# A graph layer on one core: three places for the adjacency tiles, earlier loads, no loops, a row spread by a matmul

## The chip, the cores and the metric

The kernel runs on one core of one Trainium2 chip. The metric is the device time of one execution in microseconds (us); several executions give a median. Each core has five engines with queues of their own: TensorE (PE; its weight loads are listed as PEld), VectorE (DVE), ScalarE (ACT), GpSimdE (POOL) and SyncE (SP, which here only issues DMAs). Engines wait for each other through semaphores. An engine works its queue in order, so a waiting instruction holds up all behind it.

## The reference, cut to what matters

x is 2048 x 256, adj is 2048 x 2048 with zeros and ones, float32.

```python
type_sum = adj @ x
attn_a = sigmoid(concat([type_sum, x], 1) @ Wa.T + ba)     # attn_b: Wb, bb
h = x @ W_sa
scores = (h @ a_sa[0, :256])[:, None] + (h @ a_sa[0, 256:])[None, :]
e = where(adj != 0, exp(-leaky_relu(scores, 0.01)), 0)
x_a = (e / (e.sum(1, keepdims=True) + 1e-5)) @ h
x_b = adj @ (x @ W_gcnb) + b_gcnb
out = layernorm(x + sigmoid(attn_a * x_a + attn_b * x_b))
```

## The kernel before, in words

All order is written out by hand, engine by engine. The 2048 nodes are 16 tiles of 128 rows, and a float32 product is made of rounded halves (`_hi`) and rests (`_lo`).

**First stage, once per node tile.** PE transposes the tile of x (`transpose_x`), multiplies it by W_gcnb and two gate columns into `acc_g` (`project_g`, six matmuls) and by W_sa and two score columns into `acc_e` (`project_e`, six matmuls). ACT and DVE split the results into `y` and `h`. The score columns are W_sa times the halves of a_sa. For them POOL loads a_sa into all 128 partitions (`a_bcast`, L298), and DVE makes four products with sums (L731), then `w_hi` (L736), for which `project_e(0)` waits (semaphore `small_hi`). `keep_busy` issues matmuls of zeros that nobody reads. After tile 15, the scores (`score_n99`, made by `take_h` of DVE) are transposed on PE (L503 and `spread_sl`, L434), stored to DRAM and loaded back as a row spread over the partitions (`sl_row`), since ACT needs it for the exponentials.

**Second stage, 64 quads.** An output tile is four quads; quad n takes a quarter of the 16 blocks of one row tile of adj. Per quad PE has `multiply_adj` (8 matmuls of `adjT` and `y` into `acc_g`, L464, L467) and `multiply_e` (12 matmuls of `e_hi`, `e_lo` and `h` into `acc_e`, L481, L482, L487); `multiply_adj(n + 1)` stands ahead of `multiply_e(n)`. `acc_g` and `acc_e` have two banks, so `multiply_e` of a tile waits until DVE has taken the tile two before (`z_ready`, counted up by `add_attention`, L822).

A row tile of adj goes through three buffers. POOL loads it as bf16 (`load_adj`, L310) into one of 2 places of `adj_in`; SP turns it by a DMA transpose (`turn_adj`, L267) into one of 2 places of `adj_turned`; ACT (L603, even quads) and DVE (L768, odd quads) copy it as float32 quads into 4 places of `adjT`. DVE masks the exponentials with a quad (`mask_e`, L756), ACT rounds it (`round_e`, L610), DVE takes the rest (`rest_e`, L774).

At step n DVE works on `mask_e(n + 3)`, `rest_e(n + 2)`, perhaps `copy_adjT`, and a part of the previous tile's end: gates, denominators (`make_coef`), `add_bias`, `add_attention`, residual and norm statistics. POOL normalises the row (`normalise`, with `pow` in `deviation`), and SP stores it. In SP's queue the transpose of tile t + 4, the store of tile t and a load of x again (`x_res`, for the residual) follow each other; in POOL's queue the load of tile t + 4 and the normalisation of tile t. The middle of the second stage is a loop of 16 quads on each engine (`Fori`, three turns), where waited values are computed in registers.

Of the kernel before, what the change touches and what calls it, by code (L numbers as in the profile page):

```python
# [5 lines left out]
P = 128  # L29
ALU = mybir.AluOpType  # L30
# [10 lines left out]
def gnn_layer(nc, x, adj, W_sa, a_sa, W_gcnb, b_gcnb, Wa, ba, Wb, bb, out):  # L41
# [9 lines left out]
    BODY_TILES = 2 * GT  # L51
    BODY = BODY_TILES * QPT
    TURNS = TILES // BODY_TILES
    PRO = 4
    PRO_TURNS = TILES // PRO
    FIRST = PRO
    WARM = (7, 1, 1)
    PAIRS = TILES // 2

# [16 lines left out]
    with ExitStack() as ctx:  # L76
# [14 lines left out]
        a_bcast = sb("a_bcast", [P, 2 * D])  # L91
        a_prod = sb("a_prod", [P, 2 * KC, D])
# [3 lines left out]
        xT_hi = sb("xT_hi", [P, PRO, D], F32R)  # L96
        xT_lo = sb("xT_lo", [P, PRO, D], F32R)
# [9 lines left out]
        adj_in = sb("adj_in", [P, 2, N], BF16)  # L107
        adj_turned = sb("adj_turned", [P, 2, TILES, P], BF16)
        expo = sb("expo", [P, 2, TILES, GT * P])
        adjT = sb("adjT", [P, 4, QB * P], F32R)  # L110
        e_full = sb("e_full", [P, 2, QB * P])
        e_hi = sb("e_hi", [P, 4, QB * P], F32R)
        e_lo = sb("e_lo", [P, 4, QB * P], F32R)
        x_res = sb("x_res", [P, 2, D])
        row = sb("row", [P, BODY_TILES, D])
        gates = sb("gates", [P, 2, 4])
        stats = sb("stats", [P, 2, 6])
        moments = sb("moments", [P, 2, 2])
# [7 lines left out]

# [6 lines left out]
        adj_loaded = [sem(f"adj_loaded{i}") for i in range(2)]  # L133
        turn_seen = sem("turn_seen")
        turned = [sem(f"turned{i}") for i in range(2)]
        xres_loaded = [sem(f"xres_loaded{i}") for i in range(2)]
        stored = [sem(f"stored{i}") for i in range(BODY_TILES)]

# [4 lines left out]
        warm_ready = sem("warm_ready")  # L143
        score_w = sem("score_w")
# [31 lines left out]

# [25 lines left out]
        stats_seen = sem("stats_seen")  # L202
        rstd_seen = sem("rstd_seen")
# [3 lines left out]
        x_rows = x.rearrange("(t p) d -> t p d", p=P)  # L207
# [11 lines left out]


        def exists(it, n):
            return not isinstance(it, int) or BODY * it + n < QUADS

        def run_node_tiles(eng, node_tile):

            for s in range(2, TILES - 2):
                node_tile(0, s)

        def run_steps(eng, step, head_step):

            for n in range(QPG):
                head_step(n)
            with eng.Fori(0, TURNS - 1) as it:
                for n in range(QPG, QPG + BODY):
                    step(it, n)
            for n in range(QPG, BODY):
                step(TURNS - 1, n)

        @block.sync
        def _(sp):  # L240
# [9 lines left out]
            for s in range(BODY_TILES):  # L250
                sp.sem_inc(stored[s], LOADED)
# [3 lines left out]
            for s in range(2):  # L255
                nc.sync.dma_start(x_res[:, s], x_rows[s]).then_inc(xres_loaded[s], 16)

            def turn_adj(it, s):


                sp.wait_ge(adj_loaded[s % 2], LOADED * (BODY_TILES // 2) * it + LOADED * (s // 2 + 1))
                sp.sem_inc(turn_seen, 1)
                if not (isinstance(it, int) and BODY_TILES * it + s < 2):
                    for parity in range(2):
                        sp.wait_ge(adjT_ready[parity], BODY // 2 * it + QPT // 2 * (s - 1))
                        sp.sem_inc(turn_seen, 1)
                nc.sync.dma_start_transpose(adj_turned[:, s % 2], adj_in[:, s % 2]).then_inc(turned[s % 2], 16)  # L267

            for s in range(BODY_TILES):
                turn_adj(0, s)  # L270


            def store_row(t, s):
                sp.wait_ge(out_ready, t + 1)
                nc.sync.dma_start(out_rows[t], row[:, s]).then_inc(stored[s], 16)

            def load_x_res(t, s):
                nc.sync.dma_start(x_res[:, s % 2], x_rows[t]).then_inc(xres_loaded[s % 2], 16)

            with sp.Fori(0, TURNS - 1) as it:  # L280
                for s in range(BODY_TILES):
                    turn_adj(it, s + BODY_TILES)
                    store_row(BODY_TILES * it + s, s)
                    load_x_res(BODY_TILES * it + s + 2, s)
            for s in range(BODY_TILES):
                store_row(TILES - BODY_TILES + s, s)
                if s < BODY_TILES - 2:
                    load_x_res(TILES - BODY_TILES + s + 2, s)
            for s in range(BODY_TILES):
                sp.wait_ge(stored[s], LOADED * (TURNS + 1))  # L290

        @block.gpsimd
        def _(pool):
# [12 lines left out]
            def load_adj(it, s):  # L306
                t = BODY_TILES * it + s
# [622 lines left out]
```

## Time and profile before

| | |
|---|---|
| median of 3 runs | 200.33 us (198.52 to 202.04) |
| the profiled execution | 199.98 us, of which the span in the trace is 198.3 us |
| granted TensorE clock, mean over the span | 0.985 of full speed |
| busy: PE, DVE, ACT, POOL | 187.0, 164.5, 142.7, 62.0 us |

The span runs from the first to the last instruction. Matmuls are pipelined: a listed duration (283 ns) holds more than the time from one start to the next (about 120 ns), so the rate is read from starts. The loads of x keep the DMA engines busy early; the first stage ends on PE at 36.80 us, the last matmul at 191.7 us.

### The profile page before, as it was taken

The page shows a single profiled execution, that of the slowest core. Times are in us where ns is not written, and L with a number is a line of the kernel's source. Part 1 is how long each engine was busy: PE and PEld are TensorE (multiplying, and loading weights), DVE is VectorE, ACT ScalarE, POOL GpSimd, SP SyncE. Part 2 cuts the span into 40 slices and gives each one's busy share as a digit, 9 for nine tenths or more (in the row PEclk, how much of TensorE's full clock was granted, in tenths as well). Part 3 has the DMA queues.
Part 4 walks back from the last instruction along what each step waited for, and adds up shares of the span by engine and source line. Part 5 has one row for each costly group of instructions (what it writes and reads, how often), then busy time and mean ns, then how long its engine had stood idle before and what let it go on. Part 6 is the DMA issues. An engine that isn't in the chain of part 4 may idle for free.

```text
span 198.3 us, 4813 instructions
## 1 busy us (share of the span) xinstructions
PE 187.0 (94%) x1519; PEld 184.6 (93%) x1519; DVE 164.5 (83%) x452; ACT 142.7 (72%) x343; POOL 62.0 (31%) x77
## 2 busy tenths in 40 slices
PE   6789999999999999999997999999999999999960
PEld 5589999999999999999996999999999999999960
DVE  0567888979988999978689999998989998999852
ACT  2537999999998778767497878877778877563220
POOL 3310110020004252625134434361616171608251
PEclk9969999999999999999999999999999999999997
DMA  4899991059841639398974396859397949520111
GB/s 167 291 285 186 169 179 31 0 107 235 138 86 23 121 71 165 74 164 129 180 161 80 86 159 145 153 119 166 70 167 150 165 89 185 105 73 2 56 53 53
DMA packets 43630, 24.96 MB, mean 126 GB/s; under 512 B 34568, under 2 KB 41376, under 8 KB 43616
## 3 DMA queue, kind: packets, MB, share of 16 engines
q1 hardware_dynamic: 40512, 14.82, 35.4%
q0 software_dynamic: 2560, 9.45, 26.6%
q10 hardware_dynamic: 544, 0.52, 0.8%
q8 instruction: 7, 0.11, 0.2%
q14 instruction: 7, 0.06, 0.1%
HBM read 22.68 MB, written 2.11 MB: 125 GB/s over the span
## 4 chain that ended last, share of the span: by engine, by line
PE 69%; DVE 11%; DMA 10%; issue 7%; POOL 1%; DVEq 1%; ACT 1%; POOLq 0%; SPq 0%; ACTq 0%
PE acc_e L481 11%; PE acc_e L487 11%; PE acc_e L482 11%; PE acc_g L464 11%; PE acc_g L467 10%; PE acc_e L402 4%; DVE e_lo L774 4%; PE acc_g L402 4%; DMA a_bcast<-in_L_gnn_a_sa_dram 3%; DMA adj_turned<-adj_in 3%; DMA adj_in<-in_adj_dram 3%; PE acc_e L407 2%; PE acc_g L407 2%; PE tr L366 1%; DVE adjT L768 1%
## 5 line engine op out<-in xcount | busy, mean ns | idle before, releaser
L481 PE MATMUL acc_e<-h,e_hi 128*128 128x260 f32 x256 | 63.9, 283 | 1.3 <-DVE row L822 1.3
L464 PE MATMUL acc_g<-y,adjT 128*128 128x260 f32 x256 | 64.6, 283 | 0.0
L482 PE MATMUL acc_e<-h,e_hi 128*128 128x256 f32 x256 | 63.7, 281 | 0.0
L467 PE MATMUL acc_g<-y,adjT 128*128 128x256 f32 x240 | 60.0, 281 | 0.0
L610 ACT CAST e_hi<-e_full 128x512 fp32r<-128x512 f32 x64 | 39.6, 618 | 17.3 <-DVE e_full L756 16.1
L756 DVE SCALAR_TENSOR_TENSOR e_full<-adjT,expo 128x512 f32<-128x512 f32 x64 | 44.3, 694 | 7.8 <-ACT adjT L603 3.9
L592 ACT ACTIVATE expo<-sl_row,score_n 128x256 f32 (+1 forms) x112 | 50.7, 500 | 0.0
L481 PEld LDWEIGHTS acc_e<-h,e_hi 128*128 128x128 f32 x256 | 48.2, 188 | 1.5 <-issue 1.5
L464 PEld LDWEIGHTS acc_g<-y,adjT 128*128 128x128 f32 x256 | 48.2, 188 | 0.0
L482 PEld LDWEIGHTS acc_e<-h,e_hi 128*128 128x128 f32 x256 | 48.2, 188 | 0.0
L774 DVE TENSOR_TENSOR e_lo<-e_full,e_hi 128x512 fp32r<-128x512 f32 x64 | 45.2, 706 | 0.7 <-ACT e_hi L610 0.5
L467 PEld LDWEIGHTS acc_g<-y,adjT 128*128 128x128 f32 x240 | 45.1, 188 | 0.0
L487 PE MATMUL acc_e<-h,e_lo 128*128 128x260 f32 x256 | 41.2, 283 | 0.0
L315 POOL TENSOR_TENSOR rstd<-moments,norm_consts 128x1 f32<-128x1 f32 x16 | 9.0, 560 | 90.9 <-DVE moments L837 90.9
L487 PEld LDWEIGHTS acc_e<-h,e_lo 128*128 128x128 f32 x256 | 34.9, 189 | 0.0
L326 POOL TENSOR_SCALAR row<-row,moments,rstd 128x256 f32<-128x256 f32 x15 | 26.4, 1763 | 3.2 <-POOL rstd L318 3.2
L603 ACT CAST adjT<-adj_turned 128x512 fp32r<-128x512 bf16 x32 | 19.6, 611 | 4.8 <-DMA adj_turned<-adj_in 4.7
L629 ACT ACTIVATE row<-row 128x256 f32<-128x256 f32 x16 | 6.7, 418 | 15.0 <-DVE row L822 15.0
L310 POOL DMA_DIRECT2D adj_in<-in_adj_dram x16 | 9.7, 604 | 16.2 <-DMA adj_turned<-adj_in 13.7
L768 DVE CAST adjT<-adj_turned 128x512 fp32r<-128x512 bf16 x32 | 14.6, 455 | 0.0
L318 POOL TENSOR_TENSOR rstd<-rstd,norm_consts 128x1 f32<-128x1 f32 x16 | 13.4, 838 | 1.3
L687 DVE TENSOR_TENSOR xT_lo<-tr,xT_hi 128x256 fp32r<-128x256 f32 x16 | 6.7, 416 | 4.1 <-ACT xT_hi L531 4.1
(81 smaller groups left out, 222.2 us busy)
## 6 DMA issues: line engine op xcount, KB each, us to landing
adj_in<-in_adj_dram POOLq DMA_DIRECT2D x16, 512.0 KB, 6.7
x_in<-in_x_dram SPq DMA_DIRECT2D x8, 256.0 KB, 6.9
x_res<-in_x_dram SPq DMA_DIRECT2D x16, 128.0 KB, 5.6
out_dram<-row SPq DMA_DIRECT2D x16, 128.0 KB, 1.9
sl_row<-sl_dram POOLq DMA_DIRECT2D x1, 768.0 KB, 4.8
w_raw<-in_L_gnn_W_gcnb_dram ACTq DMA_DIRECT2D x1, 256.0 KB, 4.0
w_raw<-in_L_gnn_W_sa_dram ACTq DMA_DIRECT2D x1, 256.0 KB, 4.2
a_bcast<-in_L_gnn_a_sa_dram POOLq DMA_DIRECT2D x1, 256.0 KB, 6.8
```

The source lines that it names most:

```text
L326: nc.gpsimd.tensor_scalar(row[:, s], row[:, s], moments[:, slot, 0:1], rstd[:, slot], ALU.subtract, ALU.mult).then_inc(out_ready, 1)
L464: last = nc.tensor.matmul(ps_g[:, 0:D + 4], blk, y[:, j, HI_PASS], start=(j == 0), stop=(j == TILES - 1))
L467: last = nc.tensor.matmul(ps_g[:, FEAT], blk, y[:, j, LO_PASS], start=False, stop=False, skip_group_check=True)
L481: nc.tensor.matmul(ps_e[:, 0:D + 4], blk, h[:, j, HI_PASS], start=(j == 0), stop=False)
L482: nc.tensor.matmul(ps_e[:, FEAT], blk, h[:, j, LO_PASS], start=False, stop=False, skip_group_check=True)
L487: last = nc.tensor.matmul(ps_e[:, 0:D + 4], e_lo[:, n % 4, b * P:(b + 1) * P], h[:, j, HI_PASS], start=False, stop=(j == TILES - 1))
L592: last = nc.scalar.activation(expo[:, grp % 2, j], sl_row[:, bass.ds(start, GT * P)], ACT.Exp, bias=score_n99[:, j, 1:2])
L603: nc.scalar.copy(adjT[:, n % 4].rearrange("p (b i) -> p b i", b=QB), adj_turned[:, tile % 2, q * QB:(q + 1) * QB]).then_inc(adjT_ready[0], 1)
L610: nc.scalar.copy(e_hi[:, n % 4], e_full[:, n % 2]).then_inc(e_hi_ready, 1)
L756: nc.vector.scalar_tensor_tensor(out=e_full[:, n % 2].rearrange("p (b i) -> p b i", b=QB), in0=adjT[:, n % 4].bitcast(F32).rearrange("p (b ...
L768: nc.vector.tensor_copy(adjT[:, n % 4].rearrange("p (b i) -> p b i", b=QB), adj_turned[:, tile % 2, q * QB:(q + 1) * QB]).then_inc(adjT_re ...
L774: nc.vector.tensor_tensor(e_lo[:, n % 4], e_full[:, n % 2], e_hi[:, n % 4].bitcast(F32), ALU.subtract).then_inc(e_lo_ready, 1)
```

## The change

`adj_in` and `adj_turned` get three places, `adjT` six. POOL issues the loads of tiles 0 to 5 ahead of all else in the second stage and then load t + 6 ahead of `normalise(t)`; SP issues transposes 0 to 5 first and then, after each store t, transpose t + 6. The quads are copied up to five steps ahead. All loops are written out, so waits are on constants and the register instructions are gone. The residual is read from `x_in`, which stays in place, and the loads into `x_res` are gone; the split tiles of x use places of `e_hi` and `e_lo` to make room. On DVE the end of the previous tile moves forward: `invert_den` and `make_gates` into the step of its first quad (k == 0), coefficient, `add_bias` and `add_attention` from k == 2 and 3 to k == 1, and the residual to k == 3 of the same tile. ACT has `scale_g` at k == 1 and `tanh_z` at k == 2. a_sa is loaded as one row by SP (fourth in its queue), and PE multiplies it by a row of ones into `acc_e[1]` (`spread_a`), from which DVE makes its products. Two more `keep_busy` matmuls stand ahead of `project_e(0)`. The transposes of the scores stand one `multiply_adj` earlier.

```diff
-    WARM = (7, 1, 1)
+    ADJ_IN, ADJ_TURNED, ADJ_T = 3, 3, 6
+    WARM = (7, 1, 1, 2)
...
+            nc.sync.dma_start(a_row[:], a_sa).then_inc(a_in, 16)
             for n in range(1, PAIRS):
                 nc.sync.dma_start(x_in[:, n], x_pairs[n]).then_inc(x_loaded[n], 16)
...
+            for t in range(2 * ADJ_TURNED):
+                turn_adj(t)
+            for t in range(TILES):
+                store_row(t)
+                if t + 2 * ADJ_TURNED < TILES:
+                    turn_adj(t + 2 * ADJ_TURNED)
...
-            nc.gpsimd.dma_start(a_bcast[:], a_sa[0].partition_broadcast(P)).then_inc(a_in, 16)
+            nc.gpsimd.memset(ones_row[:], 1.0).then_inc(ones_ready, 1)
...
+            for t in range(LAST):
+                if t + 2 * ADJ_IN < TILES:
+                    load_adj(t + 2 * ADJ_IN)
+                normalise(t)
...
                 if t == 0:
+                    spread_a()
                     pe.wait_ge(w_gcnb_lo, 1)
...
+            def spread_a():
+                pe.wait_ge(a_in, LOADED)
+                pe.wait_ge(ones_ready, 1)
+                nc.tensor.matmul(acc_e[1][:], ones_row[:], a_row[:], start=True, stop=True).then_inc(a_spread, 1)
...
+            keep_busy(WARM[3])
+            project_e(0)
...
-            multiply_adj(0, 0)
-
-
-            multiply_adj(0, 1)
+            multiply_adj(0)
             pe.wait_ge(h_lo_ready, TILES)
...
-            dve.wait_ge(a_in, LOADED)
+            dve.wait_ge(a_spread, 1)
...
+                if k == 0 and tile > 0:
+                    invert_den(tile - 1)
+                    make_gates(tile - 1)
+                if k == 1 and tile > 0:
+                    make_attention_coef(tile - 1)
+                    add_bias(tile - 1)
+                    add_attention(tile - 1)
+                if k == 3 and tile > 0:
+                    add_residual(tile - 1)
```

PE before, from the projections of tile 1 to those of W_sa (`x_loaded1` is the second pair of x tiles):

```order
L407 MATMUL acc_g<-w_lo,xT_hi 128x260 x2
L366 MATMUL tr<-ident,x_in 128x128 [waits x_loaded1]
L366 MATMUL tr<-ident,x_in 128x128 x3
L402 MATMUL acc_e<-w_hi,xT_hi 128x258 [waits small_hi,w_sa_hi]
L402 MATMUL acc_e<-w_hi,xT_hi 128x258
```

PE now, from the middle of `project_g(0)` to the same place (the halves of x lie in `e_hi` and `e_lo`):

```order
L331 MATMUL acc_g<-w_hi,e_lo 128x260
L327 MATMUL acc_e<-a_row,ones_row 128x512 [waits ones_ready,a_in]
L336 MATMUL acc_g<-w_lo,e_hi 128x260 [waits gate_w_lo,w_gcnb_lo]
L336 MATMUL acc_g<-w_lo,e_hi 128x260
L331 MATMUL acc_g<-w_hi,e_hi 128x260 [waits xT_hi_ready]
L331 MATMUL acc_g<-w_hi,e_hi 128x260
L331 MATMUL acc_g<-w_hi,e_lo 128x260 [waits xT_lo_ready]
L331 MATMUL acc_g<-w_hi,e_lo 128x260
L336 MATMUL acc_g<-w_lo,e_hi 128x260 x2
L291 MATMUL tr<-ident,x_in 128x128 [waits x_loaded1]
L291 MATMUL tr<-ident,x_in 128x128 x3
L342 MATMUL acc_e<-e_hi 128x512 x2
```

The spreading matmul waits for its row inside `project_g(0)`, and two matmuls of zeros fill the place ahead of `project_e(0)`.

PE before, at the seam of the two stages (the whole of `multiply_adj(1)`, then the transposes of the scores):

```order
L464 MATMUL acc_g<-y,adjT 128x260
L467 MATMUL acc_g<-y,adjT 128x256
L464 MATMUL acc_g<-y,adjT 128x260
L467 MATMUL acc_g<-y,adjT 128x256
L464 MATMUL acc_g<-y,adjT 128x260
L467 MATMUL acc_g<-y,adjT 128x256
L464 MATMUL acc_g<-y,adjT 128x260
L467 MATMUL acc_g<-y,adjT 128x256
L503 MATMUL tr<-ident,score_n 16x128
L434 MATMUL tr<-ident,score_n 128x128 x2
```

PE now, the same place (from the last matmuls of the first stage, L336):

```order
L336 MATMUL acc_e<-w_lo,e_hi 128x258 x2
L393 MATMUL acc_g<-y,adjT 128x260
L396 MATMUL acc_g<-y,adjT 128x256
L393 MATMUL acc_g<-y,adjT 128x260
L396 MATMUL acc_g<-y,adjT 128x256
L393 MATMUL acc_g<-y,adjT 128x260
L396 MATMUL acc_g<-y,adjT 128x256
L393 MATMUL acc_g<-y,adjT 128x260
L396 MATMUL acc_g<-y,adjT 128x256
L429 MATMUL tr<-ident,score_n 16x128
L363 MATMUL tr<-ident,score_n 128x128 x2
```

Between the first stage and the transposes there were 16 matmuls (`multiply_adj` of quads 0 and 1), now there are 8.

## Rows read from the trace of the kernel before

**Rows 1.** Windows: busy us (count) by engine, granted clock, DMA share, GB/s.

```profile
10.00:15.00 5.00, 4.42 (x24) 4.46 (x25) 3.30 (x16) 1.90 (x7) 0.72 (x2) 0.66 1.06 279
...
100.00:110.00 10.00, 8.72 (x73) 8.51 (x72) 9.33 (x24) 8.37 (x20) 3.89 (x4) 1.00 0.60 117
...
120.00:130.00 10.00, 10.00 (x86) 10.00 (x86) 9.35 (x24) 8.43 (x21) 4.36 (x4) 1.00 0.78 149
```

**Rows 2.** Windows of one us, PE only: busy (count), granted clock, DMA share, GB/s.

```profile
9.00:10.00 1.00, 0.28 (x3) 1.00 1.09 381
...
12.00:13.00 1.00, 1.00 (x7) 0.50 0.97 280
```

**Rows 3.** Timeline, first 11 us: start, us, engine, line, operation [idle before].

```profile
1.83 0.25 SPq L245 DMA_DIRECT2D gate_rows<-in_L_gnn_Wb_dram  x1
1.83 0.77 POOL L298 DMA_DIRECT2D a_bcast<-in_L_gnn_a_sa_dram  x1 [0.23 <-issue]
...
5.53 0.13 PEld L422 LDWEIGHTS tr<-ident,gate_rows 8*128 8x128 f32 x1 [0.17 <-DMA gate_rows<-in_L_gnn_Wb_dram]
...
6.54 0.40 PE L402 MATMUL acc_g<-w_hi,xT_lo 128*128 128x260 f32 x2
...
8.63 0.66 PE L366 MATMUL tr<-ident,x_in 128*128 128x128 f32 x4 [0.45 <-DMA x_in<-in_x_dram]
8.76 0.42 DVE L731 CUSTOM_DVE_ANT_0 a_prod<-w_raw,a_bcast 128x256 f32<-128x256 f32 x1 [1.54 <-DMA a_bcast<-in_L_gnn_a_sa_dram]
...
10.57 0.48 PE L402 MATMUL acc_e<-w_hi,xT_hi 128*128 128x258 f32 x2 [1.29 <-DVE w_hi L736]
```

**Rows 4.** Chain that ended last: start, us, engine and line.

```profile
17.34 0.22 PE tr L366 x2
...
19.01 0.22 PE tr L366 x2
...
151.53 0.48 PE acc_e L487 x4
...
153.91 0.48 PE acc_e L487 x4
...
156.34 0.48 PE acc_e L487 x4
```

**Rows 5.** Timeline at the seam, DVE and PE apart.

```profile
38.11 0.48 DVE L695 SCALAR_TENSOR_TENSOR h<-acc_e,node_scale,h 128x256 fp32r<-128x256 f32 x1
...
36.80 0.28 PE L464 MATMUL acc_g<-y,adjT 128*128 128x260 f32 x1
...
37.74 0.29 PE L464 MATMUL acc_g<-y,adjT 128*128 128x260 f32 x1
...
38.69 0.27 PE L503 MATMUL tr<-ident,score_n 128*16 128x128 f32 x1
```

**Rows 6.** Waits: us in total, times, longest us.

```profile
PE acc_e L481 <- DVE row L822: 1.3, 1, 1.3
...
DVE e_full L756 <- ACT adjT L603: 3.9, 5, 1.3
```

**Rows 7.** Timeline of DVE, the same mask (quad 0) of two tiles in a row.

```profile
118.25 0.69 DVE L756 SCALAR_TENSOR_TENSOR e_full<-adjT,expo 128x512 f32<-128x512 f32 x1
...
127.47 0.69 DVE L756 SCALAR_TENSOR_TENSOR e_full<-adjT,expo 128x512 f32<-128x512 f32 x1
```

**Rows 8.** DMA: issues with KB and us to landing; queue of instructions (packets, MB, share).

```profile
q8 instruction: 7, 0.11, 0.2%
...
adj_in<-in_adj_dram POOLq DMA_DIRECT2D x16, 512.0 KB, 6.7
...
adj_turned<-adj_in SPq DMA_TRANSPOSE x16, 4.3
...
sl_dram<-sl_tiles POOLq DMA_DIRECT2D x1, 8.0 KB, 3.7
```

**Rows 9.** Timeline of the end, last DVE instruction.

```profile
195.66 0.41 DVE L902 TENSOR_SCALAR row<-row,moments,rstd 128x256 f32<-128x256 f32 x1 [0.95 <-POOL rstd L318]
```

More of the change, by code:

```diff
@@ L217, in gnn_layer, with node_tiles @@
         block = ctx.enter_context(nc.Block())
[L221 to L237, printed above, removed]
+        def node_tiles():
+            return range(2, TILES - 2)
         @block.sync
@@ L517, in step @@
-            def step(it, n):
-                if exists(it, n + 1):
-                    multiply_adj(it, n + 1)
-                multiply_e(it, n)
-            run_steps(pe, step, head_step)
+            for n in range(QUADS):
+                if QPT <= n + 1 < QUADS:
+                    multiply_adj(n + 1)
+                multiply_e(n)
         @block.scalar
         def _(act):
-            def split_x(it, s):
-                act.wait_ge(xT_tr, PRO * it + s + 1)
-                if not (isinstance(it, int) and PRO * it + s < PRO):
-                    act.wait_ge(proj_g_done, PRO * it + s - PRO + 1)
-                nc.scalar.copy(xT_hi[:, s % PRO], tr[s % PRO][:, 0:D]).then_inc(xT_hi_ready, 1)
@@ L581, in _ @@
-            for s in range(2):
-                scale_node(0, s)
-                take_h(0, s)
-            run_node_tiles(act, node_tile)
-            def exponentiate(it, grp, pair):
-                start = (BODY_TILES * P) * it + GT * P * grp
-                for j in (2 * pair, 2 * pair + 1):
-                    last = nc.scalar.activation(expo[:, grp % 2, j], sl_row[:, bass.ds(start, GT * P)], ACT.Exp,
-                                                bias=score_n99[:, j, 1:2])
-                last.then_inc(expo_ready, 2)
@@ L596, in copy_adjT, with exponentiate @@
-            def copy_adjT(it, n):
+            for t in range(2):
+                take_y(t)
+                split_x(t + 2)
+            for t in range(2):
+                scale_node(t)
+                take_h(t)
+            for t in node_tiles():
+                node_tile(t)
+            def exponentiate(grp, part):
+                each = TILES // QPG
+                for j in range(each * part, each * part + each):
+                    last = nc.scalar.activation(expo[:, grp % 2, j], sl_row[:, GT * P * grp:GT * P * (grp + 1)],
+                                                ACT.Exp, bias=score_n99[:, j, 1:2])
+                last.then_inc(expo_ready, each)
@@ L639, in _, with tanh_z @@
-            take_h(PRO_TURNS - 1, PRO - 1)
+                act.wait_ge(gate_ready, tile + 1)
+                if tile >= ROWS:
+                    act.wait_ge(stored[tile % ROWS], LOADED * (tile // ROWS))
+                nc.scalar.mul(row[:, tile % ROWS], acc_g[slot][:, FEAT], gates[:, slot, 1:2]).then_inc(g_scaled, 1)
+            def tanh_z(tile):
+                act.wait_ge(z_ready, tile + 1)
+                r = row[:, tile % ROWS]
+                nc.scalar.activation(r, r, ACT.Tanh, scale=0.5).then_inc(z_tanh, 1)
@@ L740, in _ @@
                                     ALU.subtract).then_inc(score_w_lo, 1)
[L741 to L749 removed]
+            for t in range(2):
+                take_y(t)
+                split_x(t + 2)
+            for t in range(2):
+                take_h(t)
+            for t in node_tiles():
+                node_tile(t)
@@ L805, in make_coef, with make_attention_coef @@
                 nc.vector.reciprocal(gate[:, 2:3], gate[:, 2:3]).then_inc(den_inv_ready, 1)
+            def make_attention_coef(tile):
+                done, gate = tile + 1, gates[:, tile % 2]
                 dve.wait_ge(den_inv_ready, done)
```

605 lines of the change are left out of this document (265 added, 340 removed).

## The prediction

> **What bounds the kernel now.** I read the windows first, then the chain of waits, then the timeline at the places where the chain leaves PE. The windows say that PE is the bound: it is busy without a break in stretches such as 120 to 130 us, while DVE has 9.35 and ACT 8.43 of 10 [rows 1]. The chain gives PE's pace in the second stage: the last four matmuls of a quad start at 151.53 and 153.91, 2.38 us apart [rows 4], so a tile of four quads takes 9.55 and 64 quads some 153. Nothing in the change touches the number of matmuls, so a gain can only come from time in which PE stands still or runs slowly. There are three such places. (a) PE gets to the first `project_e` at 10.57, after 1.29 idle, because the chain behind `a_bcast` was late: issued at 1.83, its first reader on DVE starts at 8.76 after a wait of 1.54 [rows 3]. (b) After this the granted clock falls from 1.00 to 0.50, that is from 2.4 to 1.2 GHz, for some microseconds [rows 2]; the stretch 10 to 15 us has a mean of 0.66 [rows 1]. What went before the fall is a PE that was busy 0.28 of the microsecond from 9 to 10 [rows 2]. (c) In the stretch 100 to 110 PE is busy 8.72 of 10 [rows 1], and one wait of 1.3 us, for `add_attention` (L822), makes up for it [rows 6]. Behind the last matmul comes a tail (last DVE instruction at 195.66 [rows 9], then a store) that the change leaves alone in its steps.
>
> **The change part by part.** The sum is made against the profiled execution, 199.98 us (span 198.3, so 1.7 lie around it); the median of the three runs is 0.35 above it.
>
> *a_sa by a matmul.* The row is issued fourth on SP, right behind the second gate row (1.83, 0.25 long), which PE had at 5.53 [rows 3]. A row issued some 0.3 later should be there by about 6.0. PE asks for it after the four first matmuls of `project_g(0)`: the last pair starts at 6.54 [rows 3] and takes 0.24, so at 6.78. (A node tile takes 19.01 - 17.34 = 1.67 [rows 4], of which 0.22 are its two transposes, so 12 matmuls take 1.45, or 0.121 each.) The trace has no matmul like `spread_a`. Its 512 columns at the rate of 260 in 0.121 would take 0.24; the float32 transposes take 0.11 for 128 columns [rows 4], which makes 0.44 for 512; I allow twice that, 0.88, as the upper end. The rows nearest in type are the transposes, so I take 0.44. Then DVE can begin near 7.4 (0.2 for the hand-over, an estimate) and not at 8.76, 1.35 earlier. Its four products now read one operand from the PSUM bank. I give 0.05 for each, 0.2 in all, which is the difference between a DVE duration of 0.48 with an accumulator as operand and 0.42 without (L695 [rows 5] against L731 [rows 3]). So `small_hi` comes about 1.15 earlier, near 9.4. PE itself reaches `project_e(0)` thus: 7.22, then 0.24 and 0.72 for the rest of the two `project_g`, then the transposes, which wait for the second pair of x tiles. That came at 8.63 [rows 3]; the new DMA pushes its issue by some 0.3, and the 256 KB of `a_bcast` (128 x 512 float32) no longer share the DMA engines, so I leave it at 8.6 (0.3 either way). Four transposes 0.44, two matmuls of zeros 0.48: 9.5. Thus `project_e(0)` starts at 9.5 where it started at 10.57: **-1.05** (from -1.3 to -0.5).
> The Trainium skill ("FP8 and Floating Point Precision", section TensorE Precision Notes) says that true FP32 takes four passes through the array. By that the spread would be 4 x 0.24 = 0.95 (an estimate from that page and the rate in the rows), DVE's products would start 0.5 later, and the gain would be 0.55; no row here shows such a matmul.
>
> *The clock.* Before the first `project_e` PE then has no gap of more than some tenths, because the spread, the earlier products and the two matmuls of zeros fill what was idle. I expect the fall to go. Its price: from 10.57 [rows 3] to the end of the first stage at 36.80 [rows 5] are 26.23 us. At the full level I count 12 node tiles of 1.67 (20.04), four half tiles' worth for `project_e` of tiles 0 and 1 and two whole tiles 14 and 15 without transposes (2 x 0.725 + 2 x 1.45 = 4.35), and `spread_sl` 0.22: 24.6. So **-1.6** (0 if the fall stays).
>
> *The transposes of the scores, one `multiply_adj` earlier.* This is a loss. They wait for `h_lo_ready` of tile 15, which DVE gives at 38.11 + 0.48 = 38.59 [rows 5]. PE used to be there at 38.69, after 16 matmuls, just in time; now it is there after eight, at 37.74 [rows 5]. ACT and DVE have the same steps in the same order up to this point, and they start from PE's last projection, so PE stands still for 0.85 to 0.95, and all behind it in its queue with it. Nothing later was waiting, so nothing gives it back: **+0.9**.
>
> *Three places, earlier loads, forward steps.* A tile needs about 6.7 for its load and 4.3 for its transpose [rows 8], together more than the 9.55 of a tile, and with two places, behind stores and normalisations, the copies came late: masks waited 3.9 for them in five places [rows 6], and the last of these delays came out at `add_attention`. With three places each and six quads, transpose t + 3 can go when tile t is copied, two quads before its own `multiply_e`, and is wanted nine quads (21 us) later. In SP's queue the store of tile t, ready about nine quads after the tile began, stands ahead of transpose t + 6, which can't go before its tenth quad anyway; in POOL's queue load t + 6 waits for transpose t + 3, which is through some four quads before `normalise(t)` has its data. Neither holds up the other. And `z_ready` now comes two steps earlier. So the wait goes: **-1.3**. What is late next is DVE itself: from one mask to the same mask a tile later it took 127.47 - 118.25 = 9.22 [rows 7], 0.33 under PE's 9.55. Without register instructions this can only shrink; new waits (gates on ACT's tanh, denominators on PE) fall in the same 0.33.
>
> *Loops.* The chain shows a turn of the loop: 153.91 to 156.34 is 2.43, not 2.38 [rows 4]. Three turns make 0.1 at most; I count nothing. The loads of `x_res` and their waits cost PE nothing before, and nothing is gained by their going but DMA time.
>
> Sum: -1.05 - 1.6 + 0.9 - 1.3 = -3.05. 199.98 - 3.05 = **196.9 us**, 1.7% under the median of 200.33.
>
> **The rivals.**
> *The clock falls all the same*, since gaps stay near the second pair of x (8.63 [rows 3]): 196.9 + 1.6 = 198.5. For it: the fall came from sparse work in a stretch where DMA-bound waits remain. Against: PE would be idle for tenths, not 1.7 us.
> *The seam costs nothing*, because `take_h` of tile 15 comes earlier when the first stage was not slowed at its start: 196.0. Against: ACT and DVE follow PE's projections of the last tiles in the same order as before, whenever the stage began.
> *The supply of adj stays late* (the change does not do what it says): three loads at once in the early, full stretch (DMA share 1.06 [rows 1]) and the same 6.7 + 4.3 per tile: 196.9 + 1.3 = 198.2.
> *The row of a_sa is late.* `spread_a` stands in the middle of PE's queue; if the row lands with the bulk of x, as late as `a_bcast` did (8.6, just ahead of its reader at 8.76 [rows 3]), then the spread, the products and `project_e(0)` follow at 8.6 + 0.44 + 0.2 + 1.8 + 0.2 = 11.2, and the clock falls too: 196.9 + 1.7 + 1.6 = 200.2.
> *Slower: DVE becomes the bound.* At k == 0 it now waits for ACT's tanh of logits that it made one instruction earlier in its own queue, and at k == 1 for `scale_g`. If these round trips cost more than 0.33 a tile, PE follows DVE. At 0.8 a tile DVE takes 10.0, and 15 tiles at 0.45 over 9.55 cost 7: 204. From 0.55 a tile on (9.78) the kernel is slower than before. For it: DVE is the engine with the least room. Against: in DVE's queue a mask and a rest (0.69 for a mask [rows 7]) stand between most partners.
> *Fetching instructions.* Written-out code is longer; before, the queue for instructions moved 0.11 MB in 7 packets [rows 8]. A fetch that is not hidden costs at most what the small DMA of `sl_tiles` took, 3.7 [rows 8]: 200.6. The Trainium skill ("Runtime: NRT & Kernel Launch", section Instruction fetch mechanics) speaks against it: it calls the crossing of a block of instructions mostly hidden and a taken branch the costly thing; the turn of the loop above cost 0.05.
>
> **How the numbers follow.** Chances: the forecast 0.57, the clock still falling 0.14, the seam free 0.09, adj late 0.08, the row late 0.04, DVE the bound 0.05, fetches 0.03. The range reaches down to the free seam with the upper end of the start (195.5) and up over the falling clock and late adj, with some tenths for either (199.3). A change of 2% is about what a measurement of this kernel can tell from none: 196.3 and 204.3 are the marks. Below 196.3 are most of the free seam and the lower part of the forecast, together 0.29; above 204.3 the worst of DVE and fetches, 0.05; the rest is between, 0.66.
>
> **What would show it.** In the profile after: `project_e(0)` at about 9.5 and node tiles of 1.67 from the start, granted clock 1.00 in 10 to 15; the first stage at its end near 34.1; a new PE wait of 0.9 for DVE's `h` at the transposes of the scores; no wait of PE in 100 to 110, nor of masks for copies; the last matmul near 188.6. I am wrong if the clock has a fall in another place, if PE waits for DVE in each tile, or if the start is set by `spread_a` and its row.

## The result, and the profile after

The changed kernel takes 197.34 us (median of 20 executions, 196.79 to 197.77); the kernel before, run beside it, 199.56 (20 executions, 197.26 to 206.09). The ratio is 0.9928, 95% interval 0.9903 to 0.9953: 0.7% faster, by well under the 2% of the marks. Ratios leave disturbed executions out; medians and ranges hold all, and the medians lie 1.1% apart. The forecast was 196.9.

The ranges say as much as the medians: before spreads over 9 us, and its best is as fast as the changed kernel's middle; after spreads over 1 us. The profiled execution of after took 196.99 us (span 195.2; before 199.98 and 198.3).

Windows of after, with columns as in [rows 1]:

```profile
10.00:15.00 5.00, 5.00 (x43) 5.00 (x43) 4.07 (x17) 3.63 (x13) 0.42 (x1) 1.00 0.80 149
100.00:110.00 10.00, 10.00 (x86) 10.00 (x86) 8.70 (x24) 8.07 (x19) 3.23 (x4) 1.00 0.70 126
...
40.00:180.00 140.00, 140.00 (x1175) 140.00 (x1174) 122.92 (x325) 110.00 (x246) 43.86 (x55) 1.00 0.60 109
```

PE never stands still from 40 to 180, and the clock of the stretch 10 to 15 is 1.00 (2.4 GHz) where [rows 1] had 0.66. DVE fell from 9.33 to 8.70 of 10. The timeline of after at the start, PE and DVE, answers to [rows 3]:

```profile
6.83 1.12 PE L327 MATMUL acc_e<-a_row,ones_row 1*128 1x512 f32 x2
7.88 0.51 PE L336 MATMUL acc_g<-w_lo,e_hi 128*128 128x260 f32 x2
...
9.29 0.71 PE L342 MATMUL acc_e<-e_hi 128*128 128x512 f32 x2
10.00 0.48 PE L331 MATMUL acc_e<-w_hi,e_hi 128*128 128x258 f32 x2
...
8.11 0.42 DVE L628 CUSTOM_DVE_ANT_0 e_full<-w_raw,acc_e 128x256 f32<-128x256 f32 x1 [0.95 <-PE acc_e L327]
8.46 0.42 DVE L628 CUSTOM_DVE_ANT_0 e_full<-w_raw,acc_e 128x256 f32<-128x256 f32 x1
```

The spreading matmul holds PE from 6.83 to 7.88, `project_e(0)` starts at 10.00 instead of 10.57. At the seam and at the end (timeline, PE and DVE), to be set against [rows 5]:

```profile
34.50 0.28 PE L393 MATMUL acc_g<-y,adjT 128*128 128x260 f32 x1
...
35.32 0.28 PE L396 MATMUL acc_g<-y,adjT 128*128 128x256 f32 x1
36.34 0.28 PE L429 MATMUL tr<-ident,score_n 128*16 128x128 f32 x1 [0.74 <-DVE h L595]
...
35.80 0.48 DVE L595 SCALAR_TENSOR_TENSOR h<-acc_e,node_scale,h 128x256 fp32r<-128x256 f32 x1
...
188.09 0.64 PE L416 MATMUL acc_e<-h,e_lo 128*128 128x260 f32 x4
```

The new gap is there: 1.02 from the start of one matmul to the next, where 0.12 is usual. Waits of after (us in total, times, longest), against [rows 6]:

```profile
DVE gates L695 <- PE acc_e L416: 7.0, 13, 1.1
...
PE acc_e L342 <- DVE e_hi L610: 1.4, 1, 1.4
...
PE tr L429 <- DVE h L595: 0.7, 1, 0.7
```

PE's wait for `add_attention` and DVE's for late copies are gone; now DVE waits for PE (7.0 us) and so does ACT (27.1), as they should where PE is the bound. (The 1.4 is the start-up, ahead of the first matmul.)

In the kernel before the last group of matmuls (timeline, PE) is this:

```profile
191.06 0.64 PE L487 MATMUL acc_e<-h,e_lo 128*128 128x260 f32 x4
```

With it the 3.1 us between the two spans can be laid out: up to `project_e(0)` -0.57; from there to the first `multiply_adj` 26.23 to 24.50, -1.73; from there to the last group 154.26 to 153.59, -0.67, which is the seam's +0.90 and -1.57 for the rest; behind it -0.13. The experiments ask which edits these belong to, and whether they are there in every execution.

### The profile page after: what moved, and what is told of

Its sections match the earlier page's. It is cut to its first block, busy times and chain, and to the rows that moved or that the text cites. A ratio compares the mean times of both kernels' runs of the same rounds, so it can differ in the third digit from the quotient of the medians.

```text
span 195.2 us, 4353 instructions
## 1 busy us (share of the span) xinstructions
PE 186.5 (96%) x1523; PEld 183.3 (94%) x1523; DVE 158.8 (81%) x452; ACT 143.9 (74%) x343; POOL 52.2 (27%) x77
## 4 chain that ended last, share of the span: by engine, by line
PE 94%; DVE 3%; ACT 1%; issue 0%; POOLq 0%; POOL 0%
PE acc_e L416 16%; PE acc_e L410 16%; PE acc_e L411 16%; PE acc_g L393 15%; PE acc_g L396 14%; PE acc_g L331 4%; PE acc_e L331 4%; PE acc_e L342 2%; PE tr L291 2%; PE acc_g L336 2%; PE acc_e L336 2%; PE acc_g L391 1%; PE acc_e L327 1%; ACT h L458 0%; POOLq L52 0%
## 5 line engine op out<-in xcount | busy, mean ns | idle before, releaser
L521 ACT CAST e_hi<-e_full 128x512 fp32r<-128x512 f32 x64 | 39.8, 622 | 28.8 <-PE acc_e L416 27.1
L503 ACT ACTIVATE expo<-sl_row,score_n 128x256 f32<-128x256 f32 x112 | 50.7, 502 | 0.0
L671 DVE TENSOR_TENSOR e_lo<-e_full,e_hi 128x512 fp32r<-128x512 f32 x64 | 44.0, 687 | 7.7 <-ACT e_hi L521 7.7
L249 POOL TENSOR_TENSOR rstd<-moments,norm_consts 128x1 f32<-128x1 f32 x16 | 3.0, 189 | 96.7 <-DVE moments L734 96.7
L258 POOL TENSOR_SCALAR row<-row,moments,rstd 128x256 f32<-128x256 f32 x15 | 22.0, 1469 | 1.6
L252 POOL TENSOR_TENSOR rstd<-rstd,norm_consts 128x1 f32<-128x1 f32 x16 | 14.4, 900 | 1.2
L663 DVE CAST adjT<-adj_turned 128x512 fp32r<-128x512 bf16 x32 | 13.5, 421 | 0.0
L589 DVE TENSOR_TENSOR e_lo<-tr,e_hi 128x256 fp32r<-128x256 f32 x16 | 6.7, 417 | 4.1 <-ACT e_hi L449 4.1
```

The source lines that it names most:

```text
L258: nc.gpsimd.tensor_scalar(row[:, t % ROWS], row[:, t % ROWS], moments[:, t % ROWS, 0:1], rstd[:, t % 2], ALU.subtract, ALU.mult).then_inc( ...
L503: last = nc.scalar.activation(expo[:, grp % 2, j], sl_row[:, GT * P * grp:GT * P * (grp + 1)], ACT.Exp, bias=score_n99[:, j, 1:2])
L521: nc.scalar.copy(e_hi[:, n % E], e_full[:, n % FULL]).then_inc(e_hi_ready, 1)
L671: nc.vector.tensor_tensor(e_lo[:, n % E], e_full[:, n % FULL], e_hi[:, n % E].bitcast(F32), ALU.subtract).then_inc(e_lo_ready, 1)
```

## The experiments

**The kernel before, two more profiled executions.** Nothing is changed.

> The unchanged kernel once more, for a second profile of it. Theory (what the prediction priced is there only in some executions): the clock's fall near 11 us (1.6) and the wait for add_attention (1.3) come and go, so an execution near 197.3 shows neither and one near 200 shows one or both. Rival (they are in every execution, and the spread of 197.3 to 206 comes from elsewhere, the tail or the start): both stand in this profile too, at any time.

> The same kernel, a third profile; expectations as for the second. If all three profiles have the fall of the clock and only the wait differs, the theory holds for the wait alone.

They took 198.0 and 197.4 us. Windows and PE's waits of the second:

```profile
9.00:10.00 1.00, 0.15 (x2) 1.00 1.10 377
...
10.00:15.00 5.00, 4.70 (x39) 4.73 (x40) 4.26 (x17) 3.00 (x10) 0.54 (x1) 1.00 0.74 207
...
PE acc_e L402 <- DVE w_hi L736: 1.1, 1, 1.1
PE acc_e L481 <- DVE row L822: 0.5, 1, 0.5
```

Both have a clock of 1.00 from 10 to 15, so the fall of [rows 2] belongs to some executions of before, not to all. And PE was busy 0.15 of the microsecond from 9 to 10, less than the 0.28 ahead of the fall in [rows 2]: such a gap alone doesn't bring the fall. The wait for `add_attention` is in all three, as 0.5, 1.0 and 1.3.

The traces also show where this wait comes from. The second again (timelines of DVE, POOL, SP, ACT and PE):

```profile
78.81 0.18 DVE L837 BATCH_NORM_AGGREGATE moments<-stats 128x2 f32<-128x6 f32 x1 [0.15 <-DVE stats L834]
83.11 0.63 POOL L310 DMA_DIRECT2D adj_in<-in_adj_dram  x1
89.61 1.99 SPq L267 DMA_TRANSPOSE adj_turned<-adj_in  x1
96.03 0.62 ACT L603 CAST adjT<-adj_turned 128x512 fp32r<-128x512 bf16 x1 [1.78 <-DMA adj_turned<-adj_in]
96.84 0.69 DVE L756 SCALAR_TENSOR_TENSOR e_full<-adjT,expo 128x512 f32<-128x512 f32 x1 [0.99 <-ACT adjT L603]
104.15 0.48 DVE L822 SCALAR_TENSOR_TENSOR row<-acc_e,gates,row 128x256 f32<-128x256 f32 x1
104.77 0.38 PE L481 MATMUL acc_e<-h,e_hi 128*128 128x260 f32 x1 [0.53 <-DVE row L822]
```

These rows follow row tile 7 of adj (the first is tile 0). Its load stands in POOL's queue behind the normalisation of output tile 2, and that needs DVE's `moments`. The transpose follows the load, and both come too late: ACT waits 1.78 for the turned tile, DVE's mask waits 0.99 for ACT, and 7.31 later DVE gets to `add_attention`, for which PE is waiting. From late mask to `add_attention` it is 7.31 or 7.32 in all three profiles, with DVE busy 6.8 of it. The masks of tiles 6 and 7 together waited 2.38, 2.09 and 1.63, and the second stage (first `multiply_adj` to last group) took 154.26, 153.93 and 153.46. So the time lost goes with the late copies.

**The seam put back.** `multiply_adj(1)` stands again ahead of the transposes of the scores.

```diff
             multiply_adj(0)
+            multiply_adj(1)
             pe.wait_ge(h_lo_ready, TILES)
...
-            for n in range(1, QPT):
+            for n in range(2, QPT):
```

> The changed kernel with the transposes of the scores back behind two multiply_adj. Theory (the gap of 0.9 at the seam is paid in full): the gap is gone from the waits of PE, span 0.7 to 0.9 shorter, near 194.4, time near 196.5. Rival (the earlier transposes give it back by feeding ACT and DVE sooner): the gap goes, but PE waits as long in the first quads, and the time stays at 197.3.

196.28 us (6 executions, 195.77 to 196.74), ratio to before 0.9898 (0.9854 to 0.9942). PE's only wait is the start-up, the second stage of the profile takes 152.67 and not 153.59, and the median is 1.06 under that of after. The gap of 0.90 was a pure loss.

**Two places, in the changed order of SP.**

```diff
-    ADJ_IN, ADJ_TURNED, ADJ_T = 3, 3, 6
+    ADJ_IN, ADJ_TURNED, ADJ_T = 2, 2, 6
```

> The changed kernel with two places for adj_in and adj_turned instead of three (so four loads and transposes run ahead instead of six); six places of adjT, the forward steps and the plain loads stay. Theory (the forward steps of DVE and ACT and the six quads take the wait away as much as the third places): copies come later, masks wait some, but PE still does not wait: 197.3, at most 0.3 more. Rival (the third places do it): masks wait 4 us or more and PE waits about 1.3 again in most executions: 198.6.

249.63 us (248.68 to 250.4), ratio 1.2592 (1.2532 to 1.2653). Neither theory had this. SP's DMA issues and a wait in this kernel:

```profile
89.82 0.33 SPq L218 DMA_DIRECT2D out_dram<-row  x1
90.26 5.28 SPq L213 DMA_TRANSPOSE adj_turned<-adj_in  x1
103.47 0.33 SPq L218 DMA_DIRECT2D out_dram<-row  x1
103.90 5.30 SPq L213 DMA_TRANSPOSE adj_turned<-adj_in  x1
...
ACT adjT L514 <- DMA adj_turned<-adj_in: 71.0, 12, 7.8
```

Each transpose goes out right behind a store. With two places SP's line reads "store t, then transpose t + 4", and the store waits for the end of tile t, which comes after quads that this transpose should long have fed. A tile then takes 13.6 (89.82 to 103.47) and not 9.55. The kernel varied two things, so the next one takes them apart.

**Two places, transposes ahead of stores.** As the last one, with SP's order of before.

```diff
             for t in range(TILES):
-                store_row(t)
                 if t + 2 * ADJ_TURNED < TILES:
                     turn_adj(t + 2 * ADJ_TURNED)
+                store_row(t)
```

> The changed kernel with two places each for adj_in and adj_turned (adjT keeps six), loads four tiles ahead, and each transpose t + 4 ahead of the store of tile t on SP, as it was before the change. Theory A (the order of SP's queue made the 250 us of the other two-place kernel, not the number of places): transposes no longer start behind stores, the time is 197.3 to 198.6, the wait of ACT's copies for the DMA under 5 us in all. Theory B (with the copies up to five steps ahead two places are too few in any order): PE waits for e_hi behind late copies in many tiles, and the time stays above 205.

197.30 us (12 executions, 196.71 to 198.48), ratio 0.995 (0.9913 to 0.9987): the same as after. PE waits for the start-up and at the seam (0.7), for nothing else. Theory A holds; beside six quads and the forward steps the third places are worth nothing, and the queue's order 52 us. Part of the 52 is PE's clock: its mean is 0.908 of full in the slow kernel's profile and 0.996 here.

**The end of the tile in its old steps.** Three places, loads and transposes stay as changed. ACT's steps go back too (left out here).

```diff
-                if k == 0 and tile > 0:
-                    invert_den(tile - 1)
-                    make_gates(tile - 1)
                 if k == 1 and tile > 0:
+                    make_gates(tile - 1)
+                if k == 1 and tile > 1:
+                    add_residual(tile - 2)
+                if k == 2 and tile > 0:
+                    invert_den(tile - 1)
                     make_attention_coef(tile - 1)
+                if k == 3 and tile > 0:
                     add_bias(tile - 1)
                     add_attention(tile - 1)
-                if k == 3 and tile > 0:
-                    add_residual(tile - 1)
```

> The changed kernel with the end of the previous tile in its old steps: gates at k == 1, denominators and coefficient at k == 2, bias and add_attention at k == 3, the residual a tile later, scale_g at k == 2 and tanh_z at k == 0 on ACT; three places, loads and transposes stay as changed. Theory A (the wait for add_attention came from late copies of adj, the three places removed it): no PE wait for add_attention, 197.3. Theory B (add_attention stood too late in its own queue, the forward steps removed the wait): a PE wait for add_attention of 0.5 to 1.3 in one or more tiles, 197.8 to 198.6.

197.65 us (12 executions), ratio 0.9949 (0.9902 to 0.9997). The profiled execution (197.43) shows no wait for `add_attention`, which is theory A, and no copy that waits for a transpose: with the loads ahead of the normalisations, that of tile 7 goes out at 63.25. But only eight executions lie between 196.67 and 197.82; four took 199.54, 199.71, 200.83 and 204.4, a spread as before's, where after's 20 stay within 1.0. What the four waited for no trace here shows (the longest has a mean clock of 0.975, the other three 0.989 to 0.992, no lower than shorter executions have).

**The end of the tile moved forward, alone.** The kernel before with only these steps of DVE and ACT changed: two places, four places of `adjT`, loops, start and seam are before's. ACT's part is left out here.

```diff
-                if k == 1 and tile > 0:
+                if k == 0 and tile > 0:
+                    invert_den(it, tile - 1)
                     make_gates(it, tile - 1)
-                if k == 1 and tile > 1:
-                    add_residual(it, tile - 2)
-                if k == 2 and tile > 0:
+                if k == 1 and tile > 0:
                     make_coef(it, tile - 1)
-                if k == 3 and tile > 0:
                     add_bias(it, tile - 1)
                     add_attention(it, tile - 1)
+                if k == 3 and tile > 0:
+                    add_residual(it, tile - 1)
```

> The kernel before with only the end of the previous tile moved forward on DVE and ACT (denominators and gates at k == 0, coefficient, bias and add_attention at k == 1, residual at k == 3; scale_g at k == 1, tanh_z at k == 2); two places, four places of adjT, loops, start and seam as before. Theory A (add_attention stood too late, and this alone made before's executions long and uneven): no PE wait for add_attention, executions within 1.5 of each other, 196.0 to 196.8 (the start as before, and the seam without its 0.9), save those in which the clock falls. Theory B (late copies of adj, from two places and four quads of adjT, are the cause): DVE still waits 3 to 4 for copies, PE still waits, 198 to 199.5 and a spread of 4 or more.

196.63 us (12 executions: nine from 196.46 to 196.88, then 197.76, 198.70 and 200.26), ratio 0.9913 (0.987 to 0.9956); before beside it 199.71. Waits, and timelines of PE, DVE, POOL and ACT:

```profile
PE acc_e L402 <- DVE w_hi L735: 1.1, 1, 1.1
...
DVE e_full L755 <- ACT adjT L603: 1.9, 6, 0.7
...
34.99 0.28 PE L464 MATMUL acc_g<-y,adjT 128*128 128x260 f32 x1
...
187.66 0.64 PE L487 MATMUL acc_e<-h,e_lo 128*128 128x260 f32 x4
...
74.24 0.18 DVE L839 BATCH_NORM_AGGREGATE moments<-stats 128x2 f32<-128x6 f32 x1 [0.16 <-DVE stats L836]
77.19 0.63 POOL L310 DMA_DIRECT2D adj_in<-in_adj_dram  x1
93.61 0.61 ACT L603 CAST adjT<-adj_turned 128x512 fp32r<-128x512 bf16 x1
```

PE's wait for `add_attention` is gone, and so are the late transposes: ACT never waits for a turned tile, where the profile of before has this wait:

```profile
ACT adjT L603 <- DMA adj_turned<-adj_in: 4.7, 6, 2.1
```

The masks' remaining 1.9 is for ACT alone (0.7 of it at the start, as in before). The last three rows above are again those of tile 7, and the second stage begins at the same time as in the second look at before (34.99 and 35.00). DVE's `moments` come 4.6 earlier, POOL's load behind them 5.9 earlier, the transpose 5.4 earlier (84.16), and ACT finds the tile there. So the forward steps act on the supply of adj, by way of POOL's queue. They also bring `add_attention` itself forward, and no run here takes the two apart. But the kernel with the old steps, above, has early copies with `add_attention` in its old step, and no wait in its profile: late copies were needed for the wait. So theory B had the cause right, but not that this edit removes it; theory A's median came, but its reason isn't shown on its own.

From the first `multiply_adj` to the last group it is 152.67; before has 154.26, and after, less its gap of 0.90, 152.69. So in these profiles this edit alone gives all that the second stage has to give, in median a little more than the whole change: the change adds the gap of 0.9 to it and gets some tenths back at the start. In the second stage, three places, six quads and written-out loops show no gain beside it. The median fell by 3.1, more than the 0.8 to 1.6 that the three profiles of before lost there; what its longer executions lose wasn't profiled.

**The row by DMA again.** `a_bcast` is loaded by POOL as before, without the spreading matmul; the zeros ahead of `project_e(0)` stay.

```diff
-            nc.sync.dma_start(a_row[:], a_sa).then_inc(a_in, 16)
+            nc.gpsimd.dma_start(a_bcast[:], a_sa[0].partition_broadcast(P)).then_inc(a_in, 16)
...
-                    spread_a()
...
-            dve.wait_ge(a_spread, 1)
+            dve.wait_ge(a_in, LOADED)
```

> The changed kernel with a_sa spread by POOL's DMA into all partitions as before, without the spreading matmul; the two matmuls of zeros ahead of the first project_e stay. Theory A (the spread pays by an earlier start and by keeping PE at its full clock): DVE's products start at 8.5 to 8.9, project_e(0) at 10.3 to 10.6 after a PE wait of 0.5 to 1.0, and in some executions a granted clock under 1.00 in the stretch 10 to 15; 197.9 to 199.5. Theory B (the spread took as long as the DMA would have, since it stands 1.05 in PE's queue): project_e(0) at 10.0 to 10.2, clock 1.00, within 0.3 of 197.3.

197.50 us (nine of 12 executions from 197.09 to 198.07, three of 201.64 to 209.29 with mean clocks of 0.967 to 0.984), ratio 0.9948 (0.9911 to 0.9986). Timeline of this kernel, DVE and PE:

```profile
8.54 0.43 DVE L618 CUSTOM_DVE_ANT_0 e_full<-w_raw,a_bcast 128x256 f32<-128x256 f32 x1 [0.92 <-DMA a_bcast<-in_L_gnn_a_sa_dram]
8.89 0.42 DVE L618 CUSTOM_DVE_ANT_0 e_full<-w_raw,a_bcast 128x256 f32<-128x256 f32 x1
...
10.36 0.48 PE L321 MATMUL acc_e<-w_hi,e_hi 128*128 128x258 f32 x2 [0.88 <-DVE w_hi L623]
```

And of the two-place kernel with transposes first, which has the spreading matmul and the same pace of PE in the first 7 us:

```profile
8.56 0.42 DVE L628 CUSTOM_DVE_ANT_0 e_full<-w_raw,acc_e 128x256 f32<-128x256 f32 x1 [0.94 <-PE acc_e L327]
...
10.37 0.48 PE L331 MATMUL acc_e<-w_hi,e_hi 128*128 128x258 f32 x2
```

8.54 against 8.56, 10.36 against 10.37: at this pace of PE the matmul delivers when the DMA did. For the profiled execution theory B is right, save that `project_e(0)` is at 10.36. The three long executions are what theory A asked for ("in some executions"); no trace shows them.

**No matmuls of zeros ahead of `project_e(0)`**, in the changed kernel, and then with the row by DMA as well.

```diff
-    WARM = (7, 1, 1, 2)
+    WARM = (7, 1, 1, 0)
```

> The changed kernel without the two matmuls of zeros ahead of project_e(0). Theory A (DVE's w_hi ends last, the matmuls of zeros fill only a wait): project_e(0) at the same 10.0, a PE wait of 0.4 to 0.6 ahead of it, granted clock 1.00 in 10 to 15: 197.0 to 197.4. Theory B (the clock falls when that gap is open): granted clock 0.6 to 0.7 in 10 to 15 and 198.5 to 199. Theory C (the matmuls of zeros end last): project_e(0) earlier by 0.1 to 0.4 and 196.9 to 197.2.

> The changed kernel with a_sa spread by POOL's DMA and without the two matmuls of zeros: PE's idle time ahead of the first project_e is again as long as before, everything later as changed. Theory A (that gap makes the clock fall in some executions): project_e(0) at 10.3 to 10.4 after a wait of 1.2 to 1.5; more than a quarter of the executions 1.5 or more above their lowest, with a mean granted clock under 0.986. Theory B (the gap costs only itself, and falls of the clock come whatever PE did): 197.3 to 197.6, spread as that of the changed kernel (1.0).

The first took 197.36 us (196.88 to 197.69), ratio 0.9943 (0.9912 to 0.9973). The same group of its timeline (PE), clock 1.00 from 10 to 15:

```profile
10.39 0.48 PE L331 MATMUL acc_e<-w_hi,e_hi 128*128 128x258 f32 x2 [0.37 <-DVE w_hi L633]
```

`w_hi` ends last, and the zeros fill a wait: theory A of that kernel, at 10.39 and not 10.0, since PE came to its full pace later than in after (the two-place kernel, with the zeros, has 10.37). The second took 197.50 us (eleven of 12 from 197.13 to 197.97, one 199.17), ratio 0.9954 (0.9917 to 0.9991), with `project_e(0)` at 10.35 after a listed wait of 0.89. One execution in 12 is 1.5 over the lowest, its clock 0.988: theory A (more than a quarter, under 0.986) falls. What lowers the clock in some executions of before and in three of `row_by_dma`, when this kernel with a gap as long shows none such, stays open.

**The row earlier, with the seam put back.** If the spread is late because it stands in the middle of `project_g(0)`, it can stand ahead of it, in the place of a matmul of zeros.

```diff
-                if t == 0:
-                    spread_a()
...
-            keep_busy(WARM[2])
+            spread_a()
             project_g(0)
```

> The changed kernel with multiply_adj(1) again ahead of the transposes of the scores and with the spreading matmul moved ahead of project_g(0), in the place of the one matmul of zeros there. Theory A (DVE's products then start after its own split of x, about 0.9 earlier, and project_e(0) follows): 0.5 to 0.9 under the 196.28 of the kernel with the seam alone put back, 195.4 to 195.8. Theory B (the second pair of x or the slow clock of the first microseconds takes the place, the spread runs at half rate there): project_e(0) no earlier than 10.2, 196.0 to 196.4.

195.49 us (6 executions, 195.03 to 195.85), ratio to before 0.9847 (0.9792 to 0.9903): faster than both kernels, 1.85 under the median of after. Its timeline, PE and DVE:

```profile
6.14 1.33 PE L326 MATMUL acc_e<-a_row,ones_row 1*128 1x512 f32 x2
7.39 0.51 PE L330 MATMUL acc_g<-w_hi,e_hi 128*128 128x260 f32 x2
...
9.30 0.71 PE L341 MATMUL acc_e<-e_hi 128*128 128x512 f32 x2
9.85 0.41 PE L330 MATMUL acc_e<-w_hi,e_hi 128*128 128x258 f32 x2
...
7.63 0.42 DVE L628 CUSTOM_DVE_ANT_0 e_full<-w_raw,acc_e 128x256 f32<-128x256 f32 x1
```

DVE's products no longer wait (7.63, right behind its split of x), and `project_e(0)` starts at 9.85 instead of 10.37, now held by the zeros, as theory A had it.

**The same without the zeros.** `WARM = (7, 1, 0, 0)`.

> The kernel with the spreading matmul ahead of project_g(0) and the seam put back, now also without the two matmuls of zeros ahead of project_e(0). Theory A (there the zeros end last: DVE's w_hi starts at 9.12 and takes 0.17, the zeros hold PE until 9.85): project_e(0) at 9.4 to 9.55, no PE wait over 0.2 ahead of it, clock 1.00: 0.3 to 0.45 under 195.49, so 195.0 to 195.2. Theory B (the zeros keep the clock up, without them it falls): granted clock under 1.00 in 10 to 15 in some executions, 195.5 to 197.

Four executions took 194.98 to 195.94, three 198.8; ratio to before 0.9808 (0.9741 to 0.9875). With so few, a gain over 195.49 isn't shown. The profile fell into one of the three, and shows what that one is; the other two have its time and its mean clock, 0.995 (timeline and window):

```profile
6.14 2.05 PE L326 MATMUL acc_e<-a_row,ones_row 1*128 1x512 f32 x2
8.12 0.80 PE L330 MATMUL acc_g<-w_hi,e_hi 128*128 128x260 f32 x2
...
13.03 0.63 PE L330 MATMUL acc_e<-w_hi,e_hi 128*128 128x258 f32 x2
13.46 0.63 PE L330 MATMUL acc_e<-w_hi,e_lo 128*128 128x258 f32 x2
...
14.64 0.40 PE L330 MATMUL acc_g<-w_hi,e_lo 128*128 128x260 f32 x2
14.88 0.40 PE L335 MATMUL acc_g<-w_lo,e_hi 128*128 128x260 f32 x2
...
10.00:15.00 5.00, 5.00 (x29) 5.00 (x28) 2.38 (x10) 2.36 (x8) 0.23 (x1) 1.00 0.60 120
```

PE ran slowly from its first matmuls to about 14: pairs start 0.43 apart, later 0.24. The slow pace began ahead of the place where the zeros stood, and up to that place this kernel is the same, instruction for instruction, as the one above, which was fast from 7.39 on. So their absence didn't start it; whether two more matmuls would have ended it sooner isn't shown.

## Why the prediction came out right, and where it didn't

The 3.1 us between the spans are the forecast's 3.05, and that they agree so closely is luck: the start gave 0.48 less than forecast, while the clock (0.13), the wait (0.27) and the tail (0.13, forecast at nothing) gave more. It was also luck which execution of before the sum started from, as the clock below shows.

**The start: -1.05 forecast, -0.57 measured, and hardly any of it from the spread.** The step that failed is the size of `spread_a`: 0.44 (at most 0.88) was taken from the float32 transposes, and it took 1.05, in two recorded matmuls. That delays what it was to hasten: DVE began at 8.11, not 7.4. The Trainium skill ("FP8 and Floating Point Precision", section TensorE Precision Notes) with its four passes (by the prediction's estimate 0.95) was nearer, and the gain of 0.55 by it is what this profile shows. But the DMA would have done as well: with the spread in this place `project_e(0)` starts at 10.00 to 10.78 in six profiles, with the DMA at 10.27 to 10.57 in six. after's 10.00 is the earliest of its six, since PE was at full pace from about 5 us there and a microsecond or more later in the others, and before's 10.57 is the latest of its own. So most of the 0.57 is how these two executions went. The 0.05 for each product that reads PSUM was wrong too: two products start 0.35 apart in the rows above (8.11, 8.46), as they do with `a_bcast` in SBUF (8.54 and 8.89 in the kernel with the row by DMA).

**The clock: -1.6 forecast, -1.73 measured, and right only against that execution.** The first stage has the full level from its start, 24.50 against the counted 24.6. But the two other profiles of before have no fall and take 24.70 there. So 1.53 of the term is the fall, which is no property of the kernel, and 0.20 is steady; which edit gives the 0.20 no run tells (the written-out loops of the first stage may). The cause given, a thinly busy PE ahead of the fall, isn't enough, as the second look at before shows, and the kernel with forward steps alone, with PE busy 0.14 of the microsecond from 9 to 10 and a clock of 1.00 behind it.

**The seam: +0.9 forecast, 0.90 measured**, and 0.92 back in the second stage, 1.06 in the median, once undone. The working (DVE's `h` against where PE now stands) held to the tenth.

**The wait for `add_attention`: -1.3 forecast, about -1.6 measured; the cause was right, the cure needed less.** The profile lists 1.3, but the second stage from its first matmul to the last group is 1.59 longer in before than with forward steps alone (154.26 and 152.67). In the second look at before it is 153.46 (35.00 to 188.46), 0.8 more, with 0.5 listed. So a listed wait was some 0.3 short each time. Half of this is how the rows are made: a matmul is drawn 0.28 long where the next could start after 0.12, and idle time counts from the drawn end. (The seam shows it alone: 0.74 listed, 0.90 lost.) Another 0.10 is the first matmul behind the wait, from whose start to the next it is 0.22 (104.77 to 104.99 in the second look). As the cause the prediction named late copies, behind stores and normalisations, whose delay comes out at `add_attention`: the traces of before show this chain step by step, in the same tile all three times. As the cure it named three places, earlier loads and six quads, with `z_ready` two steps earlier as an afterthought. It didn't see that the forward steps by themselves make the loads earlier. They remove late copies and wait in the old buffers; two places do as well as three beside them. The other way round, the places and the new order without forward steps show no late copy and no wait in one profile, and four long executions in 12. So the forward steps are enough and the third places aren't needed; that the places and the order can't help is not shown.

**Loops: 0 forecast.** In the second stage 152.67 with loops (forward steps alone) and 152.69 without (after less its gap) agree; in the first there is the 0.20.

**The rivals.** DVE didn't become the bound: in `invert_den`, at k == 0, it waits 7.0 in all, for PE, at no cost to PE. Instruction fetches didn't show: 12 packets and 0.20 MB instead of 7 and 0.11, and PE is busy 140.00 of 140 from 40 to 180. The row came in time, as PE didn't wait for it. Against the medians the forecast was too good (3.4 under the 200.33, measured 2.2): its term for the clock stood for something that comes and goes. Against an execution without the fall next to nothing is gained: the second look at before has a span of 195.7, and the two-place kernel, as fast as after in the median, has 195.5 (start +0.07, first stage -0.20, second +0.12, tail -0.15). What the change gives the executions as a whole is that they lie close together.

## What to carry to other kernels

Follow a wait back through every queue it passed before curing it where it comes out. Here PE waited for DVE, DVE had lost the time on a late copy, and the copy was late because its load stood in POOL's queue behind a step that needed the end of another tile. Moving that end forward on DVE took the wait away without any more buffers. Price each wait in several executions: a fall of the clock or a long wait in one profile may be missing in the next, and a kernel's spread of times is evidence of its own. Ahead of reordering a queue, ask of each instruction what it waits for and who starves behind it: "store, then transpose" is free six tiles ahead and costs 52 us four tiles ahead.

## What the runs showed of the hardware

At PE's full pace the float32 matmul of one row by 512 columns took 1.05 us (6.83 to 7.88 in after), recorded as two.

PE's pace in the first microseconds varies between executions of the same instructions, and the column of the granted clock doesn't show it: 1.00 (2.4 GHz) in the window 10 to 15 above, while pairs of matmuls start 0.43 apart up to 13.5 and 0.24 apart from 14.6. The spread took 1.25 (6.14 to 7.39) in one kernel and 1.98 (6.14 to 8.12) in the other. The Trainium skill ("TensorE: Matmul & The Clock Gate", section Seeing it yourself) warns that the records of the clock gate are not reliable on trn2; the trace agrees. The pace is read from the starts of matmuls.
